# A two-layer cross network on one core: one more slot in split precision, and layer 0's last chunk made for two tiles at once

**Profiler page.** How to read it: one execution, slowest core, us unless ns; L and a number is a source line. 1 busy time by engine, 2 the same in 40 slices (tenths; PEclk the granted TensorE clock), 3 DMA queues, 4 the chain that set the end, 5 groups by cost and what they waited for, 6 DMA issues and landing times.

```text
span 1057.6 us, 15640 instructions
## 1 busy us (share of the span) xinstructions
PE 1022.5 (97%) x3453; PEld 653.4 (62%) x3453; DVE 911.3 (86%) x750; ACT 862.2 (82%) x2578; POOL 890.7 (84%) x514
## 2 busy tenths in 40 slices
PE   3599999999999999999999999999999999999998
PEld 2266666666666666666666666666666666666663
DVE  4699999999999999999999999999999999999750
ACT  2588888888898888889889888988988888898862
POOL 5199889888988988988898898889889889987880
PEclk8899999999999999999999999999999999999998
DMA  6988988988898888888888889888988888888420
GB/s 199 394 298 299 297 261 285 310 263 274 302 289 260 290 296 268 279 310 278 261 295 287 271 285 310 260 276 302 286 268 287 297 274 272 307 278 270 146 51 0
DMA packets 89425, 283.91 MB, mean 268 GB/s; under 512 B 12402, under 2 KB 29554, under 8 KB 64707
## 3 DMA queue, kind: packets, MB, share of 16 engines
q1 hardware_dynamic: 84354, 279.52, 80.6%
q0 software_dynamic: 4096, 4.20, 1.2%
q10 hardware_dynamic: 960, 0.03, 0.1%
HBM read 241.77 MB, written 8.39 MB: 237 GB/s over the span
## 4 chain that ended last, share of the span: by engine, by line
PE 92%; DMA 2%; POOL 2%; ACT 2%; DVE 1%; issue 0%; SPq 0%; POOLq 0%; ACTq 0%
PE out L593 49%; PE out L554 20%; PE out L571 20%; POOL z_lo L306 2%; PE out L560 1%; DMA x_dram<-emb 1%; PE f L615 1%; DMA s<-x_dram 1%; ACT z_hi L379 1%; ACT junk L367 0%; DMA emb<-in_tables,idx 0%; DVE z L477 0%; DVE z1x L477 0%; POOL emb L286 0%; PE zv L611 0%
## 5 line engine op out<-in xcount | busy, mean ns | idle before, releaser
L306 POOL TENSOR_TENSOR z_lo<-z,z_hi 128x1024 fp32r<-128x1024 f32 x320 | 757.9, 2398 | 105.6 <-ACT z_hi L379 104.4
L477 DVE TENSOR_TENSOR z<-s,f 128x2048 f32<-128x2048 f32 (+1 forms) x192 | 369.8, 1926 | 2.0
L379 ACT ACTIVATE z_hi<-z 128x2048 fp32r<-128x2048 f32 (+1 forms) x192 | 315.0, 1641 | 34.8 <-DVE z L477 31.2
L593 PE MATMUL out<-z_hi,w_hi 128*128 128x512 f32 x768 | 304.9, 397 | 1.4 <-POOL z_lo L306 1.3
L593 PE MATMUL out<-z_lo,w_hi 128*128 128x512 f32 x768 | 303.7, 395 | 0.0
L593 PE MATMUL out<-z_hi,w_lo 128*128 128x512 f32 x768 | 303.4, 395 | 0.0
L554 PE MATMUL out<-z,w0x 128*128 128x512 f32 x512 | 235.7, 604 | 19.6 <-ACT junk L360 12.6
L571 PE MATMUL out<-z1x,w1x 128*128 128x512 f32 x512 | 230.2, 592 | 0.0
L489 DVE TENSOR_TENSOR z<-s,f 128x1024 f32<-128x1024 f32 x128 | 156.0, 1221 | 62.9 <-PE out L554 54.1
L477 DVE TENSOR_TENSOR z1x<-s,f 128x1024 f32<-128x1024 f32 x128 | 155.6, 1221 | 34.2 <-ACT f L350 27.0
L593 PEld LDWEIGHTS out<-z_hi,w_hi 128*128 128x128 f32 x768 | 144.5, 188 | 49.5 <-issue 15.3
(11 more groups left out here) (66 smaller groups left out, 517.1 us busy)
## 6 DMA issues: line engine op xcount, KB each, us to landing
s<-x_dram SPq DMA_DIRECT2D x192, 1024.0 KB, 7.7
hid<-hid SPq DMA_DIRECT2D x128, 256.0 KB, 4.4
x<-x_dram SPq DMA_DIRECT2D x64, 256.0 KB, 4.0
s<-x_dram SPq DMA_DIRECT2D x64, 256.0 KB, 6.8
x_dram<-emb SPq DMA_DIRECT2D x64, 128.0 KB, 3.9
emb<-in_tables,idx_now POOLq DMA_INDIRECT x120, 5.4
z<-in_L_rec_W SPq DMA_DIRECT2D x1, 1024.0 KB, 7.0
z<-in_L_rec_W SPq DMA_DIRECT2D x1, 512.0 KB, 4.4
```

The source lines that it names most:

```text
L306: nc.gpsimd.tensor_tensor(z1_lo[:, s, :, :], z1[:, k, :, :], z1_hi[:, s, :, :].bitcast(F32), ALU.subtract).then_inc(lo_pool_done, 1)
L379: nc.scalar.activation(z1_hi[:, a:a + n, :, :], z1[:, k:k + n, :, :], ACT.Copy).then_inc(hi_pool_done, 1)
L477: nc.vector.tensor_tensor(dst, s1[:, mt % 2, j:j + n, :].unsqueeze(2).broadcast_to([P, n, 2, N]), f1[:, :, :].unsqueeze(1).broadcast_to([P ...
L593: last = nc.tensor.matmul(out1[:, model % 2, :], w[:, s, h, :], z[:, s, h, :], start=False, stop=(j == C1 - 1 and h == 1 and n == 2))
```

**Old kernel.**

| | before |
|---|---|
| time, median of 3 runs | 1059.34 us (1055.52 to 1060.78) |
| the profiled execution, its time | 1059.6 us |
| its span | 1057.6 us |
| TensorE matmul busy | 1022.5 us (97%) |
| VectorE busy | 911.3 us (86%) |
| ScalarE busy | 862.2 us (82%) |
| GpSimd busy | 890.7 us (84%) |
| SyncE's DMA queue, share of 16 engines | 80.6% |
| granted TensorE clock, mean | 0.989 |

**Task.**

```python
def _cin_layer(h, x0, W, b):
    z = jnp.einsum('bhd,bmd->bhmd', h, x0).reshape(bsz, H * M, d)
    out = jnp.einsum('bcd,oc->bod', z, W) + b[None, :, None]
    return jax.nn.relu(out)
out0 = _cin_layer(inputs, inputs, W0, b0)        # 32 x 32 products, 128 outputs
next_hidden = out0[:, :64, :]
direct0 = out0[:, 64:, :]
direct1 = _cin_layer(next_hidden, inputs, W1, b1)  # 64 x 32 products, 128 outputs
z = jnp.sum(jnp.concatenate([direct0, direct1], axis=1), axis=-1)
h = jnp.concatenate([z, dense_ctx], axis=1)
h = jnp.maximum(h @ W_top1 + b_top1, 0.0)
h = jnp.maximum(h @ W_top2 + b_top2, 0.0)
y = h @ W_top3
```

**Patch.** Layer 1 has one exact slot in place of two (slot 0), and seven split ones. Two of the split slots (3 and 6) are subtracted by VectorE from PSUM, in place of one (4); both use the same PSUM buffer `zv`. Slot 6's subtraction is made in the next step, behind layer 0's products. GpSimd has five slots as before (1, 2, 4, 5, 7).

Layer 0's last chunk is made once for two tiles: eight small DMAs bring its factors into SBUF (`x4p`, `z4p`), one multiply, one rounding and one subtraction serve both tiles, and the matmul of each tile picks its rows with weights that are zero for the other tile (`w04` has two forms). The load of `s0` is split in two halves instead.

ScalarE rounds all of a tile's slots in the tile's own step, and sums layer 1 of two tiles before directly behind `hidden`, ahead of the rounding. The first steps are ordered anew: layer 1's weights are loaded behind the first store, ScalarE's queue issues the second store, SyncE's first two steps have an order of their own, and VectorE prepares layer 1's weights behind the first tile's products.

```diff
-GROUPS = [("exact", [0]), ("exact", [1]), ("pool", [2, 3]), ("vec", [4]), ("pool", [5, 6]), ("pool", [7])]
+GROUPS = [("exact", [0]), ("pool", [1, 2]), ("vec", [3]), ("pool", [4, 5]), ("vec", [6]), ("pool", [7])]
 GN = len(GROUPS)
 POOL_SLOTS = [j for kind, slots in GROUPS if kind == "pool" for j in slots]
-VEC = [slots[0] for kind, slots in GROUPS if kind == "vec"][0]
+VEC_SLOTS = [j for kind, slots in GROUPS if kind == "vec" for j in slots]
 POOL_GROUPS = [n for n in range(GN) if GROUPS[n][0] == "pool"]
 NE = sum(kind == "exact" for kind, _ in GROUPS)
 GROUPS_OF_HALF = [sum(slots[0] < C1 // 2 for _, slots in GROUPS), GN]
-NP, NG = len(POOL_SLOTS), len(POOL_GROUPS)
+NP, NV, NG = len(POOL_SLOTS), len(VEC_SLOTS), len(POOL_GROUPS)
...
-        w04 = sb("w04", [P, P], F32R)
+        w04 = sb("w04", [P, 2, P], F32R)
...
-        s0 = sb("s0", [P, 2, 5, N])
+        s0 = sb("s0", [P, 2, 4, N])
+        x4p = sb("x4p", [P, N])
+        z4p = sb("z4p", [P, N])
...
-            sp.dma_start(w1, W1).then_inc(c_in, 16)
...
             def load0(t, model):
                 buf = model % 2
                 base, kept = base_of(t), now(landed(t, model, UNROLL, STORES))
-                copied, used = now(t - 1), now(3 * (t - 1))
-                src_x4, src_s, src_s4 = rows(base, 0, 1, 0, 1), rows(base, 0, 1, 4, 4), rows(base, F // 2, 1, 0, 1)
+                copied, used = now(t - 1), now(2 * (t - 1))
+                src_x4 = rows(base, 0, 1, 0, 1)
+                src_s = [rows(base, 2 * k, 1, 4, 2) for k in range(2)]
                 sp.wait_ge(stored[model % UNROLL], kept)
                 if model >= 2:
                     sp.wait_ge(f0_done, copied)
                     sp.wait_ge(mult0_done, used)
                 sp.dma_start(x4[:, buf, :], src_x4).then_inc(x4_in[buf], 16)
-                sp.dma_start(s0[:, buf, 0:4, :].rearrange("p k n -> p (k n)"), src_s).then_inc(s0_in[buf], 16)
-                sp.dma_start(s0[:, buf, 4, :], src_s4).then_inc(s0_in[buf], 16)
-
-            def load1(t, model):
+                for k in range(2):
+                    sp.dma_start(s0[:, buf, 2 * k:2 * k + 2, :].rearrange("p k n -> p (k n)"), src_s[k]).then_inc(s0_in[buf][k], 16)
+
+            def load_pair(t, model):
+
+                base = base_of(t)
+                kept, used = [now(landed(t + a, model + a, UNROLL, STORES)) for a in range(2)], now(t)
+                for a in range(2):
+                    sp.wait_ge(stored[(model + a) % UNROLL], kept[a])
+                if model >= 2:
+                    sp.wait_ge(lo0_done, used)
+                for part in range(2):
+                    for a in range(2):
+                        p = part * H + a * R
+                        for dst, row in ((x4p, 0), (z4p, F // 2)):
+                            src = bass.AP(x_dram, base + (a * FF + row) * N, [[N, F // 2], [0, 2], [1, N]])
+                            sp.dma_start(dst[p:p + R, :], src).then_inc(pair_in, 16)
+
+            def load1(t, model, halves=(0, 1)):
...
             store(0, 0)
+            sp.dma_start(w1, W1).then_inc(w1_in, 16)
             load0(0, 0)
-            store(1, 1)
+            load_pair(0, 0)
 
             def body(i, model):
+                if model == 0:
+                    load0(1, 1)
+                    load1(0, 0, (0,))
+                    store(2, 2)
+                    return
+                if model == 1:
+                    copies(0, 0)
+                    load0(2, 2)
+                    store(3, 3)
+                    load1(0, 0, (1,))
+                    load_pair(2, 2)
+                    return
...
+                if model % 2 == 1 and model + 1 < TILES:
+                    load_pair(i + 1, model + 1)
...
+            act.wait_ge(gathered[1], GATHERS)
+            act.dma_start(bass.AP(x_dram, FF * N, [[N, F], [GJ * D, G], [F * N, 2], [1, GJ * D]]),
+                          emb[:, 1, :, :].rearrange("p j d -> p (j d)").unsqueeze(1).broadcast_to([P, 2, GJ * D])).then_inc(stored[1], 16)
...
                 t, mt = i - LAG, model - LAG
-                if mt >= 2:
-                    sums1(t - 2, mt - 2)
-                if mt >= 1:
-                    high(t - 1, mt - 1, 5)
                 if mt >= 0:
                     fixed1(t, mt)
                 if 1 <= model <= TILES:
                     hidden(i - 1, model - 1)
-                if model < TILES:
-                    act.wait_ge(mult0_done, 3 * i + 3)
+                if mt >= 2:
+                    sums1(t - 2, mt - 2)
+                if model < TILES and model % 2 == 0:
+                    act.wait_ge(mult4_done, i + 2)
                     if model > 0:
                         act.wait_ge(prod0_done, 3 * i)
-                    nc.scalar.activation(z04[:, :], zv4, ACT.Copy).then_inc(hi0_done, 1)
+                    nc.scalar.activation(z04[:, :], z4p[:, :], ACT.Copy).then_inc(hi0_done, 2)
                 if 1 <= model <= TILES:
                     sums0(i - 1)
                 if model + 1 < TILES:
                     fixed0(i + 1, model + 1)
                 if mt >= 0:
-                    for g in range(NE, GN - 1):
+                    for g in range(1, GN):
                         high(t, mt, g)
 
             steps(act, body)
-            high(TILES - 1, TILES - 1, 5)
-            sums1(TILES - 2, TILES - 2)
-            act.wait_ge(sum1_done, TILES - 1)
-            sums1(TILES - 1, TILES - 1)
+            for t in (TILES - 2, TILES - 1):
+                act.wait_ge(sum1_done, t)
+                sums1(t, t)
...
+            def weights1():
+                for j in range(NE, C1):
+                    dve.wait_ge(w_hi_done, 4 + j // 2 * 2)
+                    src = w_of(j).rearrange("p (c n) -> p c n", n=P)
+                    nc.vector.tensor_tensor(w1_lo[:, j - NE, :, :], src, w1_hi[:, j - NE, :, :].bitcast(F32),
+                                            ALU.subtract).then_inc(w_lo_done, 1)
+                dve.wait_ge(dense_t_done, 1)
+                dve.wait_ge(zeroed, 2)
+                nc.vector.tensor_copy(zA[0:ND, :], zv[0:ND, 1, :]).then_inc(dense_done, 1)
+
+            def low(t, v):
+                dve.wait_ge(hi_vec_done, NV * t + v + 1)
+                a = VEC_SLOTS[v] - NE
                 nc.vector.tensor_tensor(z1_lo[:, a, :, :], zv[:, :, :], z1_hi[:, a, :, :].bitcast(F32),
                                         ALU.subtract).then_inc(lo_vec_done, 1)
...
             def body(i, model):
                 t, mt = i - LAG, model - LAG
                 buf = model % 2
+                first_of_pair = model < TILES and model % 2 == 0
                 if model < TILES:
-                    dve.wait_ge(s0_in[buf], landed(i, model, 2, S0S))
                     dve.wait_ge(f0_done, i + 1)
                     for k in range(2):
+                        dve.wait_ge(s0_in[buf][k], landed(i, model, 2, S0S))
                         if model > 0:
                             dve.wait_ge(prod0_done, 3 * (i - 1) + k + 1)
                         nc.vector.tensor_tensor(z0[:, k, :, :], s0[:, buf, 2 * k:2 * k + 2, :],
                                                 f0[:, :].unsqueeze(1).broadcast_to([P, 2, N]), ALU.mult).then_inc(mult0_done, 1)
-                if model < TILES:
-                    if mt >= 1:
-                        dve.wait_ge(lo_vec_done, t)
-                    elif model > 0:
-                        dve.wait_ge(lo0_done, i)
-                    nc.vector.tensor_tensor(zv4, s0[:, buf, 4, :], f0[:, :], ALU.mult).then_inc(mult0_done, 1)
+                if mt >= 1:
+                    low(t - 1, 1)
+                if first_of_pair:
+                    dve.wait_ge(pair_in, 64 * (i + 2))
+                    nc.vector.tensor_tensor(z4p[:, :], z4p[:, :], x4p[:, :], ALU.mult).then_inc(mult4_done, 2)
+                if model == 0:
+                    weights1()
 
                 def low0():
-                    if model < TILES:
-                        dve.wait_ge(hi0_done, i + 1)
-                        nc.vector.tensor_tensor(z04[H:P, :], zv4[H:P, :], z04[H:P, :].bitcast(F32), ALU.subtract).then_inc(lo0_done, 1)
+                    dve.wait_ge(hi0_done, i + 2)
+                    nc.vector.tensor_tensor(z04[H:P, :], z4p[H:P, :], z04[H:P, :].bitcast(F32), ALU.subtract).then_inc(lo0_done, 2)
 
                 if mt < 0:
-                    low0()
+                    if first_of_pair:
+                        low0()
                     return
                 dve.wait_ge(f1_done, t + 1)
                 dve.wait_ge(s1_in[mt % 2][0], landed(t, mt, 2, S1S))
-                for g in range(3):
-                    mult1(t, mt, g)
-                low0()
-                if model < TILES:
-                    dve.wait_ge(lo0_done, i + 1)
-                elif mt > 0:
-                    dve.wait_ge(lo_vec_done, t)
+                mult1(t, mt, 0)
+                mult1(t, mt, 1)
+                if first_of_pair:
+                    low0()
```

(58 more changed lines are left out.)

**Predicted.** The prediction took TensorE to bound the kernel, with VectorE deciding how much of its saving comes: 1059.3 - 12 (steady tiles) - 2 (start) = 1045 us, range 1034 to 1059.

**Effect.** The edit cost 14.3% of the run time.

The changed kernel takes 1209.9 us (median of 4 runs, 1208.91 to 1211.03) against 1059.2 us before: ratio 1.143, 95% interval 1.141 to 1.145. It is 14% slower; 1045 us was forecast.

What follows compares the result with a forecast made beforehand.

Steps and rivals of the forecast that it cites:

- halves the multiply and the subtraction, 0.69/2 + 0.70/2: VectorE, layer 0's last chunk: both instructions halve; with one added 1.22 us PSUM subtraction, 0.52 us more a tile.
- The strongest way to the other side: Rounding, subtraction and two slots' reuse of one PSUM buffer make VectorE's cycle 15.7 us; kernel 1070 us.
- A tile at 15.3 us: Steady part: predicted time of one tile, 0.19 us saved, about 12 us in all.
- TensorE's need at 15.17 us a tile: TensorE, steady part: turning slot 1 from exact into split saves 0.32 us a tile, 20 us over 64 tiles.
- ScalarE had room: ScalarE, each tile: about 1.0 us more work, less half of a short rounding, was said to fit.
- VectorE's cycle of 15.17 us, "with nothing left for new waits": VectorE, each tile: 15.49 - 0.84 + 0.52 = 15.17 us, exactly TensorE's new need.
- the waits for TensorE's buffers (0.84 us a tile): VectorE before the change: 37.9 us of waits in some 45 tiles, taken off its tile time.
- The start: forecast 2 us earlier: Kernel start: an estimated 2 us gained, from the second tile's earlier store and layer 1's later weights.

**Why the prediction was wrong.**

**The cause.** The change moved the multiply of layer 0's last chunk from operands of which one lay in PSUM to two inputs in SBUF. VectorE can't carry out such an instruction while GpSimd subtracts from SBUF, and in the steady part of the kernel it wasn't let in between two subtractions that followed each other at once. The multiply falls into a row of three (7.1 us) and 29 times of 32 it ended with the row: its median is 6.85 us in place of 0.69, and ScalarE waited for it 30 times of 32; two tiles then took 36.08 us in place of 30.97. With one input of the multiply and one of the small subtraction behind it read from PSUM instead (leftover values in place of the factors), everything else as changed, the kernel took 1049.3 us, 161 us less. With a 128x8 multiply of two SBUF inputs added to the kernel before in every second tile, that kernel went from 1057.3 to 1206.9 us. Cutting the changed kernel's multiply to 8 columns left it at 6.32 us, so the loss doesn't come from its size or from a shared rate. With a gather put between GpSimd's subtractions and both inputs still in SBUF, the multiply took 0.91 us and the kernel 1098.4 us; the small subtraction behind it then took 2.79 us in place of 0.69.

The Trainium skill (SBUF — State Buffer, Who interferes with whom) says that a VectorE instruction with two SBUF inputs contends with a GpSimd instruction that reads SBUF, as its second input comes through a read interface that both share, and that one with at most one SBUF input does not, outside the modes that use both of VectorE's port pairs. The traces agree: 6.85 us against 0.68 us with GpSimd in the same row. The page has the loser wait for the other's whole instruction; by that, the multiply would have waited at most one subtraction of 2.4 us. The last multiply did so; the 29 before that waited for the rest of a row of three. Where the page and these numbers differ, the numbers decide.

How the turn is given stays open. The last multiply came during the fourth of five subtractions and was through 0.6 us after it, in 2.08 us, although the fifth followed at once; the last ones with gathers between the subtractions, with 8 columns, and with the multiply added to the kernel before came at the same place and took 2.05, 1.55 and 2.12 us. No run tells what sets this case apart from the rows of three.

**The step that failed: "halves the multiply and the subtraction, 0.69/2 + 0.70/2".** The durations were read from rows in which the multiply had one input (f0) and the subtraction one input (zv) in PSUM. The row gave the price of a size, and it was carried over to another placement without asking who else uses SBUF at that moment. The multiply, priced at 0.34 us a tile, cost 3.42 us a tile. The new placement could be read from the diff: one factor came from `f0`, which is in PSUM, and now both are in SBUF. What it costs could not be read from the trace before, since from 60 us on no VectorE instruction there has both inputs in SBUF; GpSimd, 84% busy beside it, was the reason to ask. None of the prediction's ways to another outcome had GpSimd in it.

**The strongest way to the other side was the wrong one.** The prediction named reuse of the single PSUM buffer by two slots, with 1070 us. That chain exists and is small: with both placements in PSUM, VectorE waits 0.54 and 1.12 us in turn for ScalarE's rounding of slot 3, and two tiles still take 30.5 us, less than before.

**A tile at 15.3 us: right, once the one wait is gone.** The prediction put TensorE's need at 15.17 us a tile, 0.32 us less than before, and allowed for 0.13 us of new waits. With both placements in PSUM a tile took 15.25 us, with TensorE busy for the whole of 200 to 900 us, and 0.47 us less for two tiles is about 14 us over the kernel. The forecast had 12 us. ScalarE had room, as forecast: 909 us busy of 1047.

**VectorE's cycle of 15.17 us, "with nothing left for new waits": too high.** In that kernel VectorE waited 0.8 us a tile for ScalarE (37.6 us in 46 times) and still kept to 15.25 us, so it needs about 14.4 us. The prediction took only the waits for TensorE's buffers (0.84 us a tile) off the tile of before; the trace also has 12.6 us of waits for `f1` and 2.7 us for TensorE's matmuls of the exact slots, 0.34 us a tile. Where the rest of the difference comes from isn't shown. This error did no harm.

**The start: forecast 2 us earlier, in fact 6.3 us later.** GpSimd's first subtraction for layer 1 begins at 49.28 us before and at 55.60 us after, and about as late (55.33 us) with both placements in PSUM. Before, then after:

```profile
49.28 4.70 POOL L306 TENSOR_TENSOR z_lo<-z,z_hi 128x1024 fp32r<-128x1024 f32 x2 [25.32 <-ACT z_hi L379]
```

```profile
55.60 4.71 POOL L340 TENSOR_TENSOR z_lo<-z,z_hi 128x1024 fp32r<-128x1024 f32 x2 [20.76 <-ACT z_hi L416]
```

The chain of the first 48 us after, part of it (start us, us):

```profile
18.26 0.61 SPq L249
...
22.73 0.59 SPq L249
...
25.94 8.66 DMA x_dram<-emb
...
42.26 0.60 SPq L249
...
46.08 0.59 SPq L249
...
46.71 2.21 DMA z4p<-x_dram
49.02 0.06 DVE z4p L532
```

The pair is brought by eight DMAs, each of which costs SyncE's queue 0.6 us to issue. Eight of them (5 us) stand in front of the second tile's loads, and the second pair's stand in front of its multiply at 49.02. The forecast counted the earlier store, which did land earlier (18.2 us against 21.0), and not these issues. This is read from the chain; no run moved them alone. Together: about 14 us saved in the steady part and 6 us lost at the start fit the 8 us that were measured with both placements in PSUM.

**What to carry to other kernels.**

Price a VectorE instruction by its operands' places as well as by its size: with both inputs in SBUF and GpSimd working on SBUF beside it, it can last as long as what GpSimd still has in a row (6.85 us in place of 0.69). Keep one input of each VectorE instruction in PSUM where GpSimd is busy, as the kernel before does, or put another kind of work between two of GpSimd's instructions where the VectorE instruction falls. Here the second cure alone left the kernel at 1098.4 us, still 3.6% slower than before; the first gave 1049.3 us, but in a kernel whose last chunk has leftover values in place of its own factors, and no run had it with the right ones. A group whose minimum is the old duration and whose median is ten times that is a wait counted as busy time: look for the engine whose instruction ends when it does.

**What the runs showed of the hardware that was not expected.**

- The wait can be longer than one GpSimd instruction. An instruction of 8 columns that came 0.8 us into a row of three subtractions (2.4 us each) ended with the row, after 6.33 us. With a gather in GpSimd's order the 128x512 multiply was through 0.57 us after the subtraction in front of the gather. In a row of five, an instruction that came in the fourth was let in before the fifth, so the end of the row isn't the whole rule.
- The wait is inside VectorE's recorded duration, so VectorE's busy share rises (86% to 91%) while it does less; no row of the waits names GpSimd as what VectorE waited for.
- It goes the other way too: GpSimd's copy of 2 columns takes 0.64 us where VectorE's instruction with two SBUF inputs gets in at that moment, and about 0.17 us where that instruction has 8 columns or doesn't fall there; GpSimd's fifth subtraction behind the last multiply took 2.86 us in place of 2.40; and the gather beside the multiply, in the kernel with gathers between the subtractions, took 1.24 us in place of 0.99.
